# A three-layer token network on one core: masks, banks and the second layer's conditioning products in the first token attention

**Profile.** How to read it: one execution, slowest core, us unless ns; L and a number is a source line. 1 busy time by engine, 2 the same in 40 slices (tenths; PEclk the granted TensorE clock), 3 DMA queues, 4 the chain that set the end, 5 groups by cost and what they waited for, 6 DMA issues and landing times.

```text
span 695.8 us, 8286 instructions
## 1 busy us (share of the span) xinstructions
PE 535.0 (77%) x2697; PEld 325.5 (47%) x2697; DVE 450.1 (65%) x931; ACT 307.0 (44%) x438; POOL 284.8 (41%) x654
## 2 busy tenths in 40 slices
PE   4689899999769856332259964789999984899997
PEld 4355445454335534221144744445555433576566
DVE  6484888887081799999883556688888825410013
ACT  2434677776546421012425222357676763513321
POOL 4787858878878788788202000311111100000000
PEclk9798999999999955555568967899999999799999
DMA  8000030000040100000070000000000000000001
GB/s 243 16 7 23 12 118 5 6 5 4 5 154 4 48 2 2 2 1 1 17 257 1 1 0 0 1 0 1 1 0 1 1 1 0 1 1 0 1 0 35
DMA packets 16857, 17.06 MB, mean 25 GB/s; under 512 B 12000, under 2 KB 14800, under 8 KB 16336
## 3 DMA queue, kind: packets, MB, share of 16 engines
q10 hardware_dynamic: 3552, 9.76, 4.4%
q1 hardware_dynamic: 13264, 6.78, 3.7%
HBM read 14.84 MB, written 0.59 MB: 22 GB/s over the span
## 4 chain that ended last, share of the span: by engine, by line
PE 61%; DVE 24%; ACT 7%; issue 5%; DMA 2%; ACTq 1%; DVEq 0%
PE psum L543 9%; PE psum L531 9%; PE psum L567 9%; PE psum L585 8%; PE psum L515 7%; PE psum L356 5%; PE psum L598 4%; DVE nmx L1056 4%; DVE ws L1093 3%; ACT ws L1359 2%; DVE ws L1129 2%; DVE oT L1110 2%; DVE tmp L1135 2%; PE psum L477 1%; DMA ws<-in_skew_tail 1%
## 5 line engine op out<-in xcount | busy, mean ns | idle before, releaser
L1056 DVE TENSOR_REDUCE nmx<-psum 128x1 f32<-128x512 f32 x256 | 173.7, 689 | 44.0 <-PE psum L543 41.7
L1359 ACT ACTIVATE ws<-psum 128x1024 f32<-128x1024 f32 x128 | 130.2, 1023 | 57.3 <-PE psum L515 55.6
L543 PE MATMUL psum<-km,q 128*128 128x512 f32 x256 | 114.3, 456 | 15.2 <-DVE nmx L1056 9.4
L543 PEld LDWEIGHTS psum<-km,q 128*128 128x128 f32 x256 | 49.5, 196 | 85.3 <-DVE nmx L1056 59.2
L515 PE MATMUL psum<-q,km 128*128 128x512 f32 x256 | 81.6, 403 | 5.6 <-DVE xe L1020 4.4
L1501 POOL TENSOR_SCALAR km<-k_tmp,neg_lo 128x512 fp32r<-128x512 f32 x16 | 25.1, 1567 | 134.4 <-DVE k_tmp L1036 133.7
L531 PE MATMUL psum<-ws 128*32 128x512 f32 x512 | 68.2, 604 | 9.0 <-ACT ws L1359 6.6
L356 PE MATMUL psum<-tB,WB 96*128 96x512 f32 (+1 forms) x92 | 71.9, 781 | 0.0
L567 PE MATMUL psum<-tA,WA 128*128 128x512 f32 (+1 forms) x120 | 66.3, 635 | 7.2 <-ACT G L1472 4.6
L1472 ACT ACTIVATE G<-psum 128x512 f32<-128x512 f32 (+1 forms) x60 | 35.6, 596 | 69.6 <-PE psum L356 69.6
L1513 POOL TENSOR_TENSOR inv<-prow,power 64x3 f32<-64x3 f32 x63 | 55.4, 879 | 17.7 <-DMA prow<-gv 13.2
(11 more groups left out here) (230 smaller groups left out, 880.0 us busy)
## 6 DMA issues: line engine op xcount, KB each, us to landing
ws<-in_skew_w ACTq DMA_DIRECT2D x1, 2048.0 KB, 8.1
WA<-in_wa SPq DMA_DIRECT2D x1, 1818.0 KB, 12.6
G<-in_ada ACTq DMA_DIRECT2D x3, 592.0 KB, 5.6
W<-in_w SPq DMA_DIRECT2D x1, 1440.0 KB, 16.2
ws<-in_wb SPq DMA_DIRECT2D x1, 1363.5 KB, 8.8
WA<-in_wa ACTq DMA_DIRECT2D x1, 952.0 KB, 7.5
W<-in_w ACTq DMA_DIRECT2D x2, 360.0 KB, 9.3
W<-in_wb ACTq DMA_DIRECT2D x1, 714.0 KB, 5.3
```

The lines of the kernel that those rows point to most:

```text
L543: pe.matmul(o, q1[:, i % 2, qt * 128:(qt + 1) * 128], km[:, i % 3, c, :], start=True, stop=True).then_inc(filled[k], 1)
L1056: dve.tensor_reduce(nmx[:, g % 2, part * 4 + c:part * 4 + c + 1], o, AX.X, ALU.max, negate=True).then_inc(empty(job), 1)
L1359: act.activation(Pb[:, buf], psum[:, 2 * pr:2 * pr + 2, :], ACT.Exp, scale=float(D) ** -0.5).then_inc(empty(job), 1)
```

**Starting point.**

| | before |
|---|---|
| median of three runs | 703.18 us |
| profiled execution, its own time | 697.56 us |
| span of the profile | 695.8 us |
| mean granted TensorE clock | 0.875 |
| PE busy | 535.0 us (77%) |
| DVE busy | 450.1 us (65%) |
| ACT busy | 307.0 us (44%) |
| POOL busy | 284.8 us (41%) |
| row maxima, L1056 on DVE | 256 of 689 ns |
| mask on ACT, L1344 | 48 of 717 ns |
| mask on POOL, L1501 | 16 of 1567 ns |

**Computes.**

```python
def _attention(h, W_qkv, b_qkv, W_proj, b_proj):
    b, l, c = h.shape
    qkv = (h @ W_qkv + b_qkv).reshape(b, l, 3, H, D)
    q, k, v = (qkv[:, :, 0], qkv[:, :, 1], qkv[:, :, 2])
    scores = jnp.einsum('blhd,bmhd->bhlm', q * D ** (-0.5), k)
    attn = jax.nn.softmax(scores, axis=-1)
    o = jnp.einsum('bhlm,bmhd->blhd', attn, v).reshape(b, l, c)
    return o @ W_proj + b_proj
```

**Patch.** Five things. (1) A maximum product of a group's first unit waits for the mask of its own head only, and for n = 0 the first group's masks are made in the order in which the heads are used. (2) In units 0 to 5 the maxima rotate through four banks (4, 5, 2, 3) rather than two; banks 2 and 3 are used by the scores from unit 6 on, which get a wait for them. (3) The query product of the first group goes to bank 5 rather than to bank 7, where the key product stands. (4) The second layer's conditioning products move from units 4 and 5 to units 32, 34 (shifts and scales, half each) and 36 (gates), with bank 4 and banks 5 and 4; their readers on DVE and ACT move with them. (5) The setting of one row of G to ones moves along on DVE. Points 1 to 3 act in both token attentions.

```diff
+HEAD_ORDER = [0, 2, 1, 3]
...
+        def mask_ready(eng, n, i, c):
+            unit = n // 2 * 8 + i
+            if n == 0:
+                eng.wait_ge(km_act, masks_on_act(n, unit) + HEAD_ORDER.index(c) + 1)
+            elif c < MASKS_ON_ACT[n]:
+                eng.wait_ge(km_act, masks_on_act(n, unit) + c + 1)
+            else:
+                eng.wait_ge(km_pool, masks_on_pool(n, unit) + c - MASKS_ON_ACT[n] + 1)
...
             def ada_vectors(n, part):
+                k = 4 if n == 1 else 6
...
             def gate_vectors(n):
                 for b in range(B):
-                    k = 6 - (4, 4, 2)[n] * b
+                    k = ((6, 2), (5, 4), (6, 4))[n][b]
...
             def st_mm(n, i, kb, half):
+                if i == 0 and kb == 0:
+                    pe.wait_ge(drained[2 * half + 1], uses[2 * half + 1])
                 claim(("st", n, i, kb, half), 2 * half)
...
             def mx_mm(n, i, qt, j):
-                for c in ((0, 2, 1, 3)[j],):
-                    if n == 0 and qt == 0 and c == GR - 1:
-                        pe.wait_ge(km_act, masks_on_act(n, i + 1))
-                    k = 4 + j % 2
+                for c in (HEAD_ORDER[j],):
+                    if qt == 0:
+                        mask_ready(pe, n, i, c)
+                    k = (4, 5, 2, 3)[j] if 4 * i + qt < SCORES_AFTER else 4 + j % 2
...
             def qk_mm(n, s, i, part):
-                o = claim(("qk", n, i, part), 7)
+                k = 7 if i or part else 5
+                o = claim(("qk", n, i, part), k)
...
                     if maxima and part == 0:
                         evacuated(pe, ("qk", n, g, 0))
-                        pe.wait_ge(km_act, masks_on_act(n, n // 2 * 8 + g + 1) - (n == 0))
-                        if n == 2:
-                            pe.wait_ge(km_pool, masks_on_pool(n, n // 2 * 8 + g + 1))
...
-                    if n == 0 and u == 4:
-                        for half in range(2):
-                            ada_vectors(1, half)
-                    if n == 0 and u == 5:
+                    if n == 0 and u in (UNITS, UNITS + 2):
+                        ada_vectors(1, (u - UNITS) // 2)
+                    if n == 0 and u == UNITS + 4:
                         gate_vectors(1)
...
(vector engine)
-                    if n == 0 and u == 4:
+                    if n == 0 and u == 8:
+                        low_tail_weights(0, slice(PC, COLS[0]), 2)
+                    if n == 0 and u == UNITS + 3:
                         ada_vectors(1)
-                    if n == 0 and u == 8:
+                    if n == 0 and u == UNITS + 6:
                         for b in range(B):
                             evacuated(dve, ("gate", 1, b))
                         dve.memset(G[64:65, :, 4, :], 1.0).then_inc(ones_set, 1)
-                        low_tail_weights(0, slice(PC, COLS[0]), 2)
...
(scalar engine)
-                masks(n, 0, range(MASKS_ON_ACT[n]))
+                masks(n, 0, HEAD_ORDER if n == 0 else range(MASKS_ON_ACT[n]))
...
-                        if u == 5:
+                        if u == UNITS + 4:
                             gate_vectors(1)
```

More of the change, by code:

```diff
@@ L358, in ada_vectors @@
             def ada_vectors(n, part):
+                k = 4 if n == 1 else 6
                 if part == 0:
                     pe.wait_ge(ada_in[n], 48)
-                    claim(("ada", n), 6)
-                o = psum[:, 6, :]
+                    claim(("ada", n), k)
+                o = psum[:, k, :]
                 for kind in (2 * part, 2 * part + 1):
@@ L370, in ada_vectors @@
                 if part == 1:
-                    last.then_inc(filled[6], 1)
+                    last.then_inc(filled[k], 1)
             def gate_vectors(n):
                 for b in range(B):
-                    k = 6 - (4, 4, 2)[n] * b
+                    k = ((6, 2), (5, 4), (6, 4))[n][b]
                     o = claim(("gate", n, b), k)
@@ L595, in qk_mm @@
                 ready(s, b)
-                o = claim(("qk", n, i, part), 7)
+                k = 7 if i or part else 5
+                o = claim(("qk", n, i, part), k)
                 c = (QC, KC)[part] + g * 128
                 pe.matmul(o, WAs[n][:, c:c + 128], tA[:, b * L:(b + 1) * L], start=True, stop=False)
-                tail_mm(o, WBs[n][:, c:c + 128], tB[:, b * L:(b + 1) * L]).then_inc(filled[7], 1)
+                tail_mm(o, WBs[n][:, c:c + 128], tB[:, b * L:(b + 1) * L]).then_inc(filled[k], 1)
             def value_mm(n, s, pair):
```

**Estimate beforehand.** It took VectorE's own work, some 20.5 us, to bound the first fill. First fill -12.5, drain +4 and second fill -5 gave -13.5; with 1 us taken back for new waits, 703.2 - 12.5 = 690.7 us, range 684 to 697.

**After the run.** The kernel now needs 2.6% less time.

| | before | after |
|---|---|---|
| median | 703.51 us (699.21 to 706.31, 4 runs) | 684.61 us (684.50 to 685.34, 4 runs) |
| profiled execution, its own time | 697.56 us | 685.34 us |
| span of the profile | 695.8 us | 683.6 us |
| mean granted TensorE clock | 0.875 | 0.871 |

The ratio is 0.9739 with a 95% interval of 0.9688 to 0.9789: 18.9 us less by the medians.

The account below looks back on a forecast made before the run.

Parts of the forecast that it names:

- First fill: Units 0 to 5 of the first attention: first scores at 51 to 52 us, about 12 us gained, perhaps 12.5.
- slow start: First fill of the first attention: 2 us allowed on top of VectorE's 20.5 us of work before the first scores.
- Steady part: First scores to last maximum product of the first attention: the prediction's sum has no term for it.
- Drain: End of the first attention: conditioning halves add 1.6 us each and gates 0.7; about 4 us lost, on the path.
- The strongest way to the other side: Drain to first hidden products: clock stays 0.50, steady units gain nothing; 16 us cost against 15 gained, 704 us; no own chance.
- Second fill: Start of the second attention: first maximum about 2.5 us earlier, then about 22 us rather than 25.9; about 5 us gained.
- Rest: Projection, experts and output behind the second attention: the prediction's sum has no term for it.

**Why the prediction came out right, and which of its steps missed.**

The forecast was 690.7 us with a range of 684 to 697; measured were 684.61 us, at its lower edge. The sum was too small by some 6 us by the medians. By the two traces (12.2 us less) it was nearly met, but through misses that cancel, which is luck and not a sound sum.

**The main cause** is the first token attention. Measured from its first key product to its last transposition it lost 16.2 us in the traces: 16.8 in the fill and 7.0 in the steady part, less 7.6 given back in the drain. In the fill, 4.3 us went ahead of the first maximum product, 3.5 between it and the place where the second layer's conditioning products stood, and 8.9 from there to the first scores. Undoing single parts lengthened the fill by 8.4 us where the conditioning products were put back, by 5.7 us with the query product behind the key's split again, and by 4.9 us with two banks: 19.0 in all, more than 16.8, as the parts share waits and clock.

**First fill, 12 to 12.5 us forecast, 16.8 measured: right in mechanism, too small.** The first maximum product was put 4 us earlier; counted from the key product it came 4.3 us earlier. The term that was mis-sized is the rest, 22.5 us from there to the first scores, worked out as 20.5 us of VectorE's work plus 2 us of slow start. It took 18.5 us, with VectorE busy for 16.4. The maxima were priced at 0.69 us each, but back to back they start 0.60 us apart; and there was no slow start, as TensorE stayed at the granted clock of 1.00. With the query product alone put back behind the wait of 1.76 us the clock fell to 0.50 again and the fill took 5.7 us more. The Trainium skill, TensorE: Matmul & The Clock Gate, Part 1 (What's actually happening), says that the engine is throttled by default and activity lifts that; the trace agrees, with 0.50 behind the gap and 1.00 without it.

**Steady part, nothing forecast, 7.0 us measured: the step that failed.** The prediction read the per-head wait as a matter of the first group alone. In the first attention the old wait for three masks came first in the group's first unit, and the scores behind it in TensorE's program, which need none of these masks, started only when it was over: 0.9 us late in each of the last five groups and 1.2 us in the one before, 5.6 us in all. With that wait alone put back in groups 1 to 7 the steady part took 105.6 us rather than 99.8 and the kernel 692.2 rather than 684.6; with it alone removed from the kernel before, the steady part fell from 106.8 to 100.9 us. The row that should have been followed was PE's wait of 4.4 us in 5 times, put down to a VectorE copy (`xe`) that had ended 0.35 us before TensorE went on; the mask on ScalarE had ended 0.1 us before.

**Drain, 4 us forecast, 7.6 measured: on the path, as said, and too small.** Its forecast was two halves of 2.3 us and the gates of 1.4 us, each less the 0.7 us that TensorE idles in a unit. What was left out of the sum is the clock: behind each half it fell, and scores and values products took up to 1.15 and 1.87 us rather than 0.67 and 0.99. Summed over the chain of the drain, the excess of seven such rows over their full-clock length is about 2.8 us. The rest is about 4.8 us, close to the forecast.

**The strongest way to the other side** (the two-column products bring the clock down in the drain, which lasts through the projection, 10 to 15 us) began as described and did not last: the granted clock was 1.00 again from 166.3 us on, 10 us before the drain ended. It also assumed a steady part that gains nothing, and set 15 us of gain against the drain where the forecast had 17.5. With the conditioning products put back in the fill, the fill lost 8.4 us at their place and the drain gained 7.1, so the move paid 1.3 us even with the clock's price.

**Second fill, 5 us forecast, 2.8 measured.** The first maximum product came 2.6 us earlier (2.5 forecast). The rest of the term, 22 us rather than 25.9 to the first scores, was mis-sized (and with the 2.5 it makes 6.4 us, not the 5 of the sum): 25.9 took 463.99 us for the first scores of the kernel before, which is the first such row of the chain of waits; the timeline has them at 460.03.

```profile
460.03 0.63 PE L515 MATMUL psum<-q,km 128*128 128x512 f32 x2
```

From first maximum to first scores it was 21.9 us before and 21.7 after. The chain shows what ended last and not what came first.

**Rest, nothing forecast, 4.1 us lost in the trace.** Behind the second attention TensorE stood near 0.50 for some 12 us longer, on the same instructions. A second trace of the kernel before showed the same quick stage as the first. The cause is open. The Trainium skill, TensorE: Matmul & The Clock Gate, Part 1 (What's actually happening), says that the monitor behind the clock runs freely and does not restart with a kernel, so that places of change can differ from run to run; no run here moved that stage alone, which would show whether its place in time decides.

**Trace and medians.** 12.2 us by the traces and 18.9 by the medians: both traced executions of the kernel before (697.6 and 698.2 us) were quicker than every run of it without the two, which went from 698.5 to 707.0 us. Against the medians of 699.8 and 700.5 us that it had on other occasions, the gain would be 15 to 16 us. What its slower runs lose was not traced. Two traces of other kernels show one thing that can differ between executions: TensorE was still at the lower clock when it made the first key products (2.08 rather than 1.12 us for a pair), and 3.7 us in one and 1.3 us in the other were lost in the fill ahead of anything that had been changed or moved there.

**What to carry to other kernels.**

A wait placed at the head of a unit held back work behind it that didn't need it, here for 5.8 us: put each wait right before the instruction that reads what it waits for. When a row of waits names a releaser that ended 0.3 us earlier, look in the other engines' timelines for the instruction that ended 0.1 us before. In a short serial start, price a wait with the clock that follows it (in one trace 1.76 us came with 5.7), and when small products are moved into a stage that runs as a ring, price the products behind them at half speed for a few microseconds: here moving them gained 8.4 to 8.9 us at one place and cost 7.1 to 7.6 at the other. Before a longer stage is put down to an edit, compare the two traces up to the first instruction that the edit touches: 3.7 of 12.0 us were lost ahead of it here.

**What the runs showed of the hardware.**

- The conditioning products, 32 instructions with two columns each, fill PE's time in the rows (4.60 of 4.60 us), and yet the granted clock fell to 0.50 with them: at 54 us in the kernel before, right behind the first half in the drain after the change (1.87 us for a values product that takes 0.99), and again when they were put back (0.64 in 50.3 to 53.3 us, 0.50 in 53.3 to 56.3).
- One gap of 1.76 us ahead of the query product came with 8 us at the lower clock (0.50 in 29.7 to 37.7 us), and without the gap the clock stayed at 1.00. It is not the only way there: with two banks and no such gap the clock fell too (0.50 in 32 to 36 us).
- At the start of the program the same instructions met different clocks: the first pair of key products took 1.12 or 1.13 us in six traces and 2.08 us in two.
- Row maxima of 128 x 512 on VectorE are recorded as 0.69 us each and start 0.60 us apart when they follow each other.
- The same instructions behind the second attention met the lower clock for longer in five traces than in three others (in the second window of 10 us 0.50 against 0.66, in the third 0.50 to 0.69 against 0.83); the two traces of the kernel before agree there to 0.01 in all three windows.
